# The scaled residual in token rows on GpSimd, a set order of ring banks, and moved slots for experts and router

**Trace summary.** The page is one execution under the profiler, slowest core; times in us unless marked ns, Lnnn a source line. Parts: engine busy times, 40 slices in busy tenths (PEclk is TensorE's granted clock), DMA queues, the critical chain, the costliest instruction groups (busy, mean ns, idle before and its releaser), DMA issues.

```text
span 2568.8 us, 45236 instructions
## 1 busy us (share of the span) xinstructions
PE 2511.7 (98%) x15057; PEld 2309.8 (90%) x15057; DVE 2118.4 (82%) x6229; ACT 1812.1 (71%) x3542; POOL 451.3 (18%) x839
## 2 busy tenths in 40 slices
PE   6999999999999999999999999999999999999997
PEld 5889998999988999899998999899998999989996
DVE  6886888878888788887888878888779887898677
ACT  4767766677667776777767777677776777667775
POOL 0000221012210131101311013010240112300135
PEclk9999999999999999999999999999999999999999
DMA  1000000000000000000000000000000000000000
GB/s 40 1 19 1 4 10 1 23 4 7 8 3 20 4 7 8 23 1 4 10 4 23 1 4 10 4 22 2 4 10 4 22 1 4 13 1 4 1 10 13
DMA packets 11317, 23.10 MB, mean 9 GB/s; under 512 B 1360, under 2 KB 7760, under 8 KB 11088
## 3 DMA queue, kind: packets, MB, share of 16 engines
q1 hardware_dynamic: 11088, 20.20, 2.2%
HBM read 10.76 MB, written 9.44 MB: 8 GB/s over the span
## 4 chain that ended last, share of the span: by engine, by line
PE 74%; DVE 16%; ACT 6%; issue 3%; POOL 0%; DMA 0%; ACTq 0%; DVEq 0%; SPq 0%; POOLq 0%
PE ps L1178 21%; PE ps L1180 20%; PE ps L1179 20%; PE ps L1198 10%; DVE row_space L977 4%; DVE pt_lo L992 4%; ACT row_space L731 2%; PE ps L1323 1%; DVE pt_lo L1072 1%; ACT pt_hi L742 1%; DVE gn_raw L854 1%; ACT row_space L783 1%; DVE pt_lo L1077 1%; ACT row_space L828 0%; DVE t_tok L1015 0%
## 5 line engine op out<-in xcount | busy, mean ns | idle before, releaser
L742 ACT ACTIVATE pt_hi<-ps 128x384 fp32r<-128x384 f32 x864 | 417.1, 489 | 282.8 <-PE ps L1198 282.1
L992 DVE TENSOR_TENSOR pt_lo<-ps,pt_hi 128x384 fp32r<-128x384 f32 x864 | 473.5, 551 | 119.2 <-ACT pt_hi L742 116.4
L977 DVE TENSOR_SCALAR_CACHE_REDUCE row_space<-ps,key_bias 128x512 f32<-128x512 f32 (+1 forms) x720 | 492.7, 689 | 47.8 <-PE ps L1180 46.9
L731 ACT ACTIVATE row_space<-row_space,negmax 128x512 f32<-128x512 f32 (+2 forms) x432 | 403.1, 933 | 89.0 <-DVE negmax L986 88.0
L1198 PE MATMUL ps<-ident,row_space 128*128 128x128 f32 x2736 | 444.2, 273 | 3.7 <-ACT row_space L731 3.7
L1198 PEld LDWEIGHTS ps<-ident,row_space 128*128 128x128 f32 x2736 | 346.9, 141 | 73.6 <-ACT row_space L731 5.9
L1178 PE MATMUL ps<-pt_hi,v_hi 128*128 128x384 f32 x864 | 352.7, 408 | 13.9 <-DVE pt_lo L992 6.7
L1077 DVE TENSOR_TENSOR pt_lo<-row_space,pt_hi 128x768 fp32r<-128x768 f32 x260 | 251.2, 967 | 96.1 <-ACT pt_hi L792 96.0
L783 ACT ACTIVATE row_space<-ps,shift 128x768 f32<-128x768 f32 x260 | 234.2, 901 | 128.7 <-PE ps L1180 127.4
L1178 PE MATMUL ps<-pt_hi,tn_hi 128*128 128x384 f32 x864 | 303.4, 351 | 1.5 <-DVE pt_lo L1077 0.5
L1180 PE MATMUL ps<-pt_hi,v_lo 128*128 128x384 f32 x864 | 292.9, 339 | 0.0
(11 more groups left out here) (207 smaller groups left out, 5376.0 us busy)
## 6 DMA issues: line engine op xcount, KB each, us to landing
x_chan<-x SPq DMA_DIRECT2D x24, 384.0 KB, 4.1
y<-acc SPq DMA_DIRECT2D x48, 192.0 KB, 1.9
t_tok<-eb SPq DMA_DIRECT2D x1, 516.0 KB, 5.6
t_tok<-ew SPq DMA_DIRECT2D x1, 516.0 KB, 6.4
row_space<-wqkv SPq DMA_DIRECT2D x1, 192.0 KB, 3.3
se_sb<-se SPq DMA_DIRECT2D x1, 68.0 KB, 4.9
biases<-channel SPq DMA_DIRECT2D x1, 2.0 KB, 5.2
```

What stands on the lines that cost most here:

```text
L731: act.activation(part, part, ACT.Exp, bias=negmax[:, r:r + 1], accum_out=dparts[:, n, r, u:u + 1]).then_inc(p_rows_ready, 1)
L742: act.activation(pt_hi[:, slot, :], ring_bank(step)[:, 0:BW], ACT.Copy)\
L977: dve.tensor_scalar(row_part(n, r, a, w), ring_bank(step)[:, 0:w], key_bias[:, row:row + 1], None, ALU.add, ALU.max, accum_out=mx[:, row % ...
L992: dve.tensor_tensor(pt_lo[:, slot, :], ring_bank(step)[:, 0:BW], pt_hi[:, slot, :], ALU.subtract).then_inc(pt_lo_ready, 1)
```

**Timings so far.**

| | us | share of the span |
|---|---|---|
| median of 3 runs | 2571.59 | |
| the profiled execution | 2570.53 | |
| its span | 2568.8 | |
| TensorE (PE) busy | 2511.7 | 98% |
| VectorE (DVE) busy | 2118.4 | 82% |
| ScalarE (ACT) busy | 1812.1 | 71% |
| GpSimd (POOL) busy | 451.3 | 18% |
| TensorE busy in 0 to 60 us | 39.8 of 60 | |
| TensorE busy in 60 to 2300 us | 2222 of 2240 | |
| TensorE busy in 2530 to 2568.8 us | 24.2 of 38.8 | |

**Computes.**

```python
# x: 8 batches, 128 channels, 48 x 48 = 2304 tokens
def _L0_conv_ref(x, Wq, bq, Wk, bk, Wv, bv, se_w1, se_w2, gamma):   # called with _gn(x)
    ...
    attn = jax.nn.softmax(jnp.einsum('bci,bcj->bij', q, k), axis=-1)
    out = jnp.einsum('bcj,bij->bci', v, attn).reshape(b, c, h, w)
    y = jax.nn.sigmoid(jax.nn.relu(jnp.mean(x, axis=(2, 3)) @ se_w1.T) @ se_w2.T)
    return gamma[0] * out + x * y[:, :, None, None]
x = x + _L0_conv_ref(_gn(x), ...)          # x + x_se is the "base": per channel, scale * x + shift
t = _to_tokens(x)
t = t + _L1_attn_ref(_ln_t(t))             # softmax(t t^T) t, no projections
t = t + _L1_ffn_ref(_ln_t(t), ...)         # 8 experts 128x128, top 2 by a router
```

**Modification.** The kernel gets a second copy of x in token rows as an input (`tokens`), which a DMA brings straight into `t_tok`. Scale and shift are spread to 128 columns, transposed once a batch (`rows`), and GpSimd multiplies and adds them in `t_tok` (`baset`). The router of the block that is left over from the batch before goes from block 2 to block 1. Six expert steps of block 4 of the last batch go to slots 57 to 62. The last tile's sum is made on VectorE. The ring's banks are put into a set order once a batch.

```diff
-EARLIER_BLOCK = {1: {11: [('uln',)], 12: [('uapply',)], 15: [('ut',)]}, 2: {8: [('router',)], 10: [('gates',)]},
+EARLIER_BLOCK = {1: {8: [('uln',)], 10: [('uapply',)], 13: [('ut',)], 16: [('router',)]}, 2: {1: [('gates',)]},
...
-BASE_TILES = {(1, 9): [0], (2, 10): [1], (3, 9): [2], (3, 12): [3], (4, 10): [4], (4, 12): [5]}
+BASE_TILES = {(1, 9): [0], (2, 6): [1], (3, 6): [2], (4, 6): [3], (5, 6): [4], (5, 14): [5]}
...
-    values_lead = n >= 2 and j < 2
+    values_lead = n >= 2 and j < 2 or n == NB and j == 4
...
+    if n == 1 and j == 5:
+        s.append(("rows", b, 0))
...
-        s += [(kind, b, n - 2) for kind in ("rowsum", "ln", "lnapply", "lnhigh", "lnlow") if j == L0_SLOTS[kind]]
+        s += [(kind, b, n - 2) for kind in ("rowsum", "ln", "lnapply", "lnhigh", "lnlow")
+              if j == (2 if kind == "rowsum" and n == NB else L0_SLOTS[kind])]
...
-                  [48, 48, 49, 49, 50, 50]), (48, 51, 52, [53, 53, 54, 54, 55, 55]), (56, 59, 61,
-                  [62, 62, 63, 64, 65, 65])]
+                  [48, 48, 49, 49, 50, 50]), (48, 51, 52, [57, 57, 58, 60, 60, 62]), (56, 59, 61,
+                  [63, 63, 64, 64, 65, 65])]
-                 16: [('base', 0)], 18: [('vproj', 2)], 19: [('vproj', 3), ('qproj', 1)], 20: [('vproj', 4), ('vproj', 5)],
-                 22: [('base', 1)], 35: [('base', 2)]}
+                 18: [('vproj', 2)], 19: [('vproj', 3), ('qproj', 1)], 20: [('vproj', 4), ('vproj', 5)]}
...
+def ring_order(left):
+    order = [0, 1, 2, 3, 4, RING0, RING0 + 1]
+    turn = -left % len(order)
+    return order[turn:] + order[:turn]
...
+        if kind == "pt" and step[2] in (2, 3) and ordered < b:
+            left = ring_index["pt", b, NB - 1, NT - 1] + 1 - ring_index[step]
+            if not set(free[-3:]) & set(ring_order(left)[:2]):
+                free, ordered = ring_order(left), b
...
+            def load_tokens(b, u):
+                tiles = slice(0, 4 * TPB) if u == 0 else slice(4 * TPB, NT)
+                sp.dma_start(t_tok[:, tiles, :], tokens[b][:, tiles, :]).then_inc(tokens_loaded[u], 16)
...
+                if kind == "baset":
+                    m = step[2]
+                    t = t_tok[:, TPB * m:TPB * (m + 1), :]
+                    shape = [128, TPB, 128]
+                    pool.wait_ge(base_rows_ready, at(base_rows_ready, "rows", b, 0))
+                    pool.wait_ge(tokens_loaded[m // 4], 16 * (b + 1))
+                    pool.tensor_tensor(t, t, base_rows[:, 0, :].unsqueeze(1).broadcast_to(shape), ALU.mult)\
+                        .then_inc(base_scaled, 1)
+                    pool.wait_ge(base_scaled, at(base_scaled, *step))
+                    pool.tensor_tensor(t, t, base_rows[:, 1, :].unsqueeze(1).broadcast_to(shape), ALU.add)\
+                        .then_inc(base_tok_ready, 1)
...
-                elif kind == "base":
...
-                    act.activation(x_chan[:, cols], x_chan[:, cols], ACT.Identity, bias=yshift, scale=yscale)\
-                        .then_inc(base_done, 1)
+                elif kind == "rows":
...
+                    act.activation(base_rows[:, :, :], tiled(ring_bank(step)[:, 0:256]), ACT.Copy).then_inc(base_rows_ready, 1)
...
-                elif kind == "baset":
...
-                    act.activation(t_tok[:, TPB * m:TPB * (m + 1), :], tiled(ring_bank(step)[:, 0:BW]), ACT.Copy)\
-                        .then_inc(base_tok_ready, 1)
...
+                elif kind == "spread":
...
+                    dve.tensor_copy(rows_src[:, :, :], gs[:, 9:11].unsqueeze(2).broadcast_to([128, 2, 128])).then_inc(rows_spread, 1)
...
+                elif step == LAST_TILE:
...
+                    link(dve.tensor_tensor(total, total, term[4], ALU.add))
...
+                    link(dve.tensor_tensor(term[0], term[0], term[1], ALU.add))
+                    link(dve.tensor_tensor(term[2], term[2], term[3], ALU.add))
...
+                    link(dve.tensor_tensor(term[0], term[0], term[2], ALU.add))
...
+                    dve.tensor_tensor(total, total, term[0], ALU.add).then_inc(tile_added, 1)
...
-                elif kind == "baset":
-                    m = step[2]
-                    pe.wait_ge(base_done, at(base_done, "base", b, m // 2))
-                    transpose3(step, lambda k: x_chan[:, m * BW + k * 128:m * BW + (k + 1) * 128])
+                elif kind == "rows":
+                    wait_ring(step)
+                    pe.wait_ge(rows_spread, at(rows_spread, "spread", b))
+                    for k in range(2):
+                        ins = pe.transpose(ring_bank(step)[:, k * 128:(k + 1) * 128], rows_src[:, k, :], ident[:, :])
+                    ins.then_inc(ring_full, 1)
...
```

More of the change, by code:

```diff
@@ L47, in piece_of @@
     return next(u for u, (a, w) in enumerate(EC) if a <= j * TILE < a + w)
-EARLIER_BLOCK = {1: {11: [('uln',)], 12: [('uapply',)], 15: [('ut',)]}, 2: {8: [('router',)], 10: [('gates',)]},
+EARLIER_BLOCK = {1: {8: [('uln',)], 10: [('uapply',)], 13: [('ut',)], 16: [('router',)]}, 2: {1: [('gates',)]},
                  3: {6: [('expert', 0)], 9: [('scaled', 0)], 12: [('expert', 1)], 13: [('scaled', 1)]},
                  4: {4: [('expert', 2)], 9: [('scaled', 2)]}}
-BASE_TILES = {(1, 9): [0], (2, 10): [1], (3, 9): [2], (3, 12): [3], (4, 10): [4], (4, 12): [5]}
+BASE_TILES = {(1, 9): [0], (2, 6): [1], (3, 6): [2], (4, 6): [3], (5, 6): [4], (5, 14): [5]}
 IMAGE = {(4, 17): [('stat', 0)], (5, 4): [('stat', 1)], (5, 10): [('stat', 2), ('stat', 3)], (5, 12): [('stat', 4)], (6,
-         1): [('stat', 5)], (6, 2): [('gn_mean',)], (6, 5): [('gn_dev',)], (6, 7): [('gn_var',)], (6, 9): [('gn_norm',),
-         ('xgnorm', 0)], (6, 11): [('se_in',)], (6, 13): [('xgnorm', 1)], (6, 16): [('se_out',)], (6, 17): [('xgnorm', 2)]}
+         1): [('stat', 5)], (6, 2): [('gn_mean',)], (6, 5): [('gn_dev',)], (6, 8): [('gn_var',)], (6, 10): [('gn_norm',),
+         ('xgnorm', 0)], (6, 12): [('se_in',)], (6, 13): [('xgnorm', 1)], (6, 16): [('se_out',)], (6, 17): [('xgnorm', 2), ('spread',)]}
 L0_SLOTS = {'qproj': 12, 'ot': 4, 'tnt': 15, 'rowsum': 0, 'ln': 5, 'lnapply': 11, 'lnhigh': 15, 'lnlow': 16}
@@ L200 @@
 SOON = ("expert", "scaled", "vproj", "qproj", "score", "row_max", "gates")
-FIRST_BLOCK = {0: [('fold', 0)], 1: [('fold', 1)], 4: [('fold', 2), ('foldsplit',)], 5: [('base', 0)], 8: [('base', 1)],
-               9: [('base', 2)]}
+FIRST_BLOCK = {0: [('fold', 0)], 1: [('fold', 1)], 4: [('fold', 2), ('foldsplit',)]}
 def first_stage():
@@ L214, in first_stage @@
           ("score", 0, 0, 0, 4), ("row_max", 0, 0, 0), ("exp", 0, 0, 0, 0)]
-    rest = {8: [("gn_norm", 0)], 10: [("se_in", 0)], 13: [("se_out", 0)]}
+    rest = {8: [("gn_norm", 0)], 10: [("se_in", 0)], 13: [("se_out", 0)], 14: [("spread", 0)]}
     merge(rest, {j: [("vproj", 0, m)] for j, m in {6: 1, 7: 2, 8: 3, 10: 4, 12: 5}.items()})
@@ L271 @@
     "fold": ["ring_full", "bias_left"], "foldsplit": ["bias_folded", "e_hi_ready", "e_split"],
-    "xgnorm": ["xg_norm_ready"], "xg": ["xg_hi_ready", "xg_lo_ready"], "base": ["base_done"],
+    "xgnorm": ["xg_norm_ready"], "xg": ["xg_hi_ready", "xg_lo_ready"], "spread": ["rows_spread"], "rows": ["ring_full", "base_rows_ready"],
     "fuse": ["ring_full", "fused_hi_ready", "fused_ready"], "vproj": ["ring_full", "v_hi_ready", "key_bias_ready", "v_lo_ready"],
-    "baset": ["ring_full", "base_tok_ready"],
+    "baset": ["base_scaled", "base_tok_ready"],
     "qproj": ["ring_full", "q_hi_ready", "q_lo_ready"],
@@ L290 @@
 LAST = {"score": "score_ready", "s1": "p1_exp_ready", "o1evac": "o1_chan_ready", "o1half": "o1_chan_ready", "fold": "bias_left", "gn_dev": "gn_dev_ready", "gn_var": "gn_var_ready", "se_in": "se_hidden_ready", "se_out": "se_exp_ready",
-        "fuse": "fused_ready", "vproj": "v_lo_ready", "baset": "base_tok_ready",
+        "fuse": "fused_ready", "vproj": "v_lo_ready", "rows": "base_rows_ready",
         "qproj": "q_lo_ready", "pt": "pt_lo_ready", "ot": "o_added", "tnt": "tnt_lo_ready", "o1t": "o1_added",
@@ L296 @@
            "expert": 3, "lnapply": 2, "uapply": 2}
+LAST_BLOCK, LAST_TILE = (B - 1, NB - 1), ("scaled", B - 1, NB - 1, TPB - 1)
 def linked(step):
-    return CHAINED.get(step[0], 0)
+    return 4 if step == LAST_TILE else CHAINED.get(step[0], 0)
 def count():
@@ L324, in ring_banks @@
     had, bank, before = {}, {}, {}
+    ring_index = {step: i for i, step in enumerate(RING)}
+    ordered = -1
     for step in PLAN:
         kind, b = step[0], step[1]
+        if kind == "pt" and step[2] in (2, 3) and ordered < b:
+            left = ring_index["pt", b, NB - 1, NT - 1] + 1 - ring_index[step]
+            if not set(free[-3:]) & set(ring_order(left)[:2]):
+                free, ordered = ring_order(left), b
         if (kind, step[-1]) == ("s1", 0):
@@ L345, with build @@
 RING_BANK, BANK_BEFORE = ring_banks()
-def build(nc, x, wqkv, channel, se, ew, eb, y):
+def build(nc, x, tokens, wqkv, channel, se, ew, eb, y):
     ctx = ExitStack()
@@ L378, in build @@
```

(87 more changed lines are left out.)

**Effect.**

| | before | after |
|---|---|---|
| median of 5 runs, us | 2571.59 | 2558.99 |
| lowest to highest, us | 2570.17 to 2572.01 | 2557.83 to 2559.79 |
| span of the profiled execution, us | 2568.8 | 2556.1 |
| TensorE busy, us | 2511.7 | 2501.6 |
| TensorE not busy, us | 57.1 | 54.5 |

A forecast was written before the change was run, and what follows sets the result against it. TensorE was taken to bound the kernel, busy 2511.7 of 2568.8 us. The terms summed as 2571.6 - 14 - 3 - 6 + 2 = 2550.6 us; predicted 2551 us, range 2544 to 2560.

The forecast's parts named there:

- The transposes: Six groups a batch leave TensorE, 48 at 0.33 us, 15.8 us; new ones cost 1.8; net gain 14 us.
- The boundary of block 5: TensorE's 8 waits for o_chan total 6.6 us; moving the rowsum behind that eviction gains 3 us.
- The tail: Before the last u_tok transposes, six block 4 expert products fill a 5.83 us gap; with the last tile's sum, 6 us gained.
- The products behind the gap: Products behind the idle time before the last u_tok transposes should run at the higher clock; part of the 6 us.
- 2 us charged: 96 new GpSimd operations of about 1.3 us disturb VectorE, but the ring of banks absorbs a microsecond; 2 us added.
- The rival of the forecast: GpSimd's pairs stall VectorE, making pt_lo late: 48 pairs cost 43 us, about 2592 us; chance of slower 0.04.
- The stretched GpSimd addition: Where GpSimd and VectorE overlap, an addition took 1.17 us in place of 0.45.
- they disturb each other: GpSimd and VectorE slow one another where they overlap; 2 us charged for it.
- Router placing and bank order: Moving the router and setting the ring's bank order change nothing in the time.

**Why the prediction held, and which of its terms did not.**

The change took 12.6 us off (2571.59 to 2558.99); the forecast was 20.6 us. The main cause is the base's transposes leaving TensorE: with that part alone the kernel took 2559.7 us beside 2571.02, so 11.3 us. What the other parts gave (the last batch's end, and a little from the router's place) and what one of them cost (the order of steps at block 5) largely cancel.

**The transposes (forecast: 15.8 us of TensorE's time less 1.8 for the new ones, 14 net).** The size of the work was right: a transpose holds TensorE for 0.11 us in a row of them, three for 0.33. But all of it was counted as path, and a third of the groups stood where TensorE was about to wait for VectorE anyway. Two of the six groups a batch, and the two new transposes, lie in the blocks that also hold the router of the batch before. There the stretch took 55.16 us before, and 55.19 with only the base moved, while the wait for pt_lo (the low half of the transposed probabilities, made by VectorE) grew from 0.7 to 1.3 us. The transposes had been free there. In batch 0, which has no such router, the stretch in which one group was taken out did get 0.38 us shorter. Seven batches of 0.47 us (0.44 expected, 0.03 lost) are 3.3 us, which covers the step from 14 to the measured 11.3. The failed step: the forecast never asked what TensorE waited for next to each group.

**What that wait is.** VectorE does everything in one order, and the router puts six comparing and ranking operations, 2.0 us, ahead of the next pt_lo. With those of the left-over block cut to one element (which leaves out the choice of its two experts) the kernel took 2553.76 us, 5.2 us less than the whole change, and the pt_lo waits fell from 14.9 to 9.6 us.

**The boundary of block 5 (forecast: 3 us gained because the rowsum no longer delays the copy to o_chan). This step failed, with its sign.** The waits for o_chan did go, from 6.6 to 0.2 us, and the transition to block 5 got 0.67 us shorter; but the next stretch got 1.14 us longer, because VectorE had the same work to do before the following pt_lo. With this reordering alone undone the kernel took 2556.22 us: it cost 2.8 us, where I had counted 3 gained. The traces say the same: 1.14 less 0.67 is 0.47 us lost a batch. The step read a wait as a loss of its own, without asking whether the engine that ended it had any slack behind it.

**The tail (forecast: 6 us).** Measured: 3.45 us over the last 80. This term was mis-sized. Of the six expert products (three matmuls each) only four had stood ahead of the last second-attention product (12 matmuls, 2.8 us, not 4.2), and there TensorE then waited 0.84 us for pt_lo where a product had stood. Three of the six now run ahead of the last u_tok transposes and three behind them, so the gap was not filled: it shrank from 5.83 to 3.42 us. The products behind the gap were to run at the higher clock; from 2540.5 us on they took 0.63 us each, as in the kernel before, and 0.40 only from 2547.3 on, the clock granted in the windows view (columns: stretch, length, busy time of PE, PEld, DVE, ACT and POOL, granted clock, DMA share, GB/s) of the whole change being:

```profile
2540.00:2550.00 10.00, 10.00 (x35) 8.05 (x33) 8.31 (x31) 5.07 (x18) 5.79 (x14) 0.66 0.06 20
```

A gap of 3.42 us was still ahead of them, and 13 of the 27 expert matmuls behind it ran at the lower of the two levels (1.2 GHz). The higher level would have given almost nothing. In the trace of the kernel with GpSimd's base operations cut to 8 columns, whose end has the same work behind the same gap of 3.4 us, all 27 ran at the higher level (0.40 us each), TensorE was busy for less, and VectorE for 9.11 of 10 us:

```profile
2540.00:2550.00 10.00, 7.66 (x36) 5.88 (x36) 9.11 (x30) 3.42 (x12) 6.94 (x16) 1.00 0.03 10
```

From its last u_tok transposes to the end that trace took 16.31 us, the whole change 16.46. So a slower TensorE hardly showed there: TensorE was not what the end waited for. By place, 2.60 of the 3.45 us lie ahead of the last u_tok transposes, where the experts were moved out, and 0.85 behind them, where the last tile went to VectorE and experts came in; the two parts were not tried apart.

**GpSimd (forecast: operations of 1.3 us that disturb VectorE, 2 us charged).** They take 1.01 us and cost no time: with them cut to 8 columns the kernel took 2560.11 us, no less than the whole change. The rival of the forecast, 43 us through held-up pt_lo, is out with this. The reason is in the rows of VectorE's two kinds of pt_lo in the whole change. The kind that reads PSUM and one SBUF operand keeps its duration in all 864 cases, though GpSimd works beside 209 of them and its base operations beside 83 (counted in the trace); the kind that reads two SBUF operands does not:

```profile
L1040 DVE TENSOR_TENSOR pt_lo<-ps,pt_hi x864: 534/551/561, 45.5 to 2384.3; 128x384 fp32r<-128x384 f32 x173
```

```profile
L1125 DVE TENSOR_TENSOR pt_lo<-row_space,pt_hi x260: 940/954/1287, 200.9 to 2530.7; 128x768 fp32r<-128x768 f32 x130
```

The longest of the second kind stand beside GpSimd; without it none of the 177 of this form took more than 0.96 us. The base runs in the first attention, where VectorE's large operations read PSUM. The stretched GpSimd addition that the forecast leaned on (1.17 for 0.45 us) stands in the second attention, beside the other kind. The Trainium skill, page "SBUF — State Buffer", section "SBUF: two separate sides", says that GpSimd contends only with VectorE instructions that use a two-port mode or two SBUF inputs; by that rule the base operations leave the first attention's pt_lo alone, and the trace agrees (534 to 561 ns).

One collision did come. The normalisation of the left-over block (u_tok: one SBUF tensor in, SBUF out) fell beside a base addition in block 1 of seven batches and held VectorE for 0.98 us in place of 0.34. The rows of the whole change, then of the kernel with the base operations cut:

```profile
L1096 DVE TENSOR_SCALAR u_tok<-t_late,u_mv,u_rs x48: 331/343/987, 368.2 to 2539.1; 128x128 f32<-128x128 f32 x48
```

```profile
L1096 DVE TENSOR_SCALAR u_tok<-t_late,u_mv,u_rs x48: 337/344/502, 368.6 to 2540.9; 128x128 f32<-128x128 f32 x48
```

It came with the new slots of the left-over block: with the old ones back the longest is 0.50 us. With one SBUF input, u_tok could fall under that rule only as a two-port operation, and no run here shows whether it is one. So the forecast's "they disturb each other" was right at this one place, and the price was nothing, since blocks 0 to 2 take 55.1 us with the collision and with the base operations cut.

**Router placing and bank order (forecast: nothing).** With the bank order undone: 2559.67 us, no difference. With the router back in its old slots: 2561.23 us, of which the blocks that hold it show 1.3 us in the traces.

**The sum.** Forecast -14 - 3 - 6 + 2 = -21. By the runs and traces: -14.0 of transposes, about +3.3 of it not on the path, +2.8 in block 5, about -1 from the router's place, -3.5 in the tail, 0 from GpSimd: -12.4 beside 12.6 measured. The time lay only 1 us inside the upper end of the range. Three terms were too hopeful, by 3.3, 5.8 and 2.5 us, and two errors the other way, the 2 us charged for GpSimd and the 1 us not counted for the router, took some of that back. That the range held owes something to luck: the largest part of the mechanism was right, and one step had the wrong sign.

**What to carry to other kernels.**

Work taken off the busiest engine pays in full only where that engine does not wait soon after: look at each place for the next wait and its releaser, since a group that stands ahead of a wait is fill and costs nothing. When a wait on engine B is to be removed by reordering B's queue, ask what B has to do before the engine's next need; if the work is only moved behind one result and ahead of the next, the wait moves with it. And before charging for two engines that share a memory, look up which of their operations were stretched in the trace, and whether the new ones will stand beside that kind; and if they do, whether the engine that is held up has slack before its next result is due.

**What the chip showed beyond that.**

- A GpSimd multiply or add of 128x384 float32 took 1.01 us, and one of 128x128 0.46 us: 2.2 times for three times the elements. A short one of 128x8 took 0.20 us.
- In three of the seven traces of kernels with the new base, TensorE ran for a few microseconds at the lower clock between 2480 and 2500 us, in four it did not, with nearly the same work. The windows view of the kernel with only the base moved, then of the whole change:

```profile
2480.00:2500.00 20.00, 17.95 (x95) 17.06 (x94) 15.85 (x48) 12.46 (x23) 6.52 (x10) 0.91 0.03 10
```

```profile
2480.00:2500.00 20.00, 17.88 (x103) 16.67 (x102) 15.96 (x48) 13.51 (x23) 7.56 (x12) 1.00 0.03 10
```

In both TensorE had waited about 2 us for u_tok in this stretch. The traces with the drop are 0.9 to 1.3 us longer from the first product of the last second attention to about 2525 us. The start varies as well: the first value product began between 50.8 and 52.3 us in the eight traces, with nearly the same work ahead of it. So differences of 1 us between two kernels are not read from one trace's total, but from the stretch in which they differ.
